# One graph-network kernel: 36 early value gathers with unsplit fp32 messages, and ten of forty logit rows written by VectorE

## The diff under test

- SP: the index loads go ahead of x, the value bias ahead of the small loads; the load of WO0 moves behind the five stores and three aggregated groups, and x is loaded a second time there, because its place is used for gathered values.
- The value projection is made before queries and keys; V is stored accordingly earlier.
- One-hots for the counts are made up to 7 groups ahead (AHEAD) instead of 4, the first group before x arrives.
- POOL gathers the values of 9 groups (EARLY_V) instead of 4 before the logits are there, from then on always nine groups ahead, into 14 slots; the index copies go, and indices are read where they lie.
- ScalarE copies the counts out; the mask is made tile by tile.
- VectorE writes heads 3 and 7 of each tile (10 of 40 rows) into the stage buffers itself; ScalarE writes the other 30.
- Messages and probabilities are not split: TensorE multiplies plain fp32 one-hots with plain fp32 messages, one matmul of 512 columns and one of 8 per chunk and reached tile.
- All loops over groups are written out (no Fori) on TensorE, VectorE, ScalarE and POOL.
- The splitting of WO0 moves into groups 16 and 17 of the edge loop.

```diff
-        STAGE = [at(R_P + 6144, NODES, H0, p=TILE), at(R_W, NODES, H0, p=TILE)]
+        STAGE = [at(R_W + 5000 * n, NODES, H0, p=TILE) for n in range(2)]
+        AHEAD = 7
-        OHR = over("onehot_r", R_Q, [TILE, 2 * HALF, W], f32r)
-        MSGR = over("messages_r", R_W, [TILE, 2 * HALF, 2, D], f32r)
-        PR = over("edge_probs_r", R_O, [TILE, 2, HALF, 2, H0], f32r)
+        OHF = at(R_Q, 2, HALF, W, p=TILE)
+        PROBS = at(R_O, 4, HALF * H0, p=TILE)
-        VG = [at(R_P + HALF * D * r, HALF, D, p=TILE) for r in range(3)] + [at(R_Y, HALF, D, p=TILE)]
+        EARLY_V = 9
+        DVE_HEADS = (3, 7)
+        SLOTS = ([R_X + HALF * D * n for n in range(3)] + [R_P + HALF * D * n for n in range(6)]
+                 + [R_W + HALF * D * n for n in (0, 1, 2, 3, 5)])
+        VG = [at(offset, HALF, D, p=TILE) for offset in SLOTS]
+        def slot_of(group):
+            return group if group < len(SLOTS) else group - len(SLOTS) + 3
...
@@ SP @@
+            load(dst_i[:, :], dst_t, "idx")
+            load(src_i[:, :], src_t, "idx")
             node_transfer(X, rows_view(x), "ld_x")
             load(cols[:, :], cols_d, "cols")
-            load(src_i[:, :], src_t, "idx")
-            load(dst_i[:, :], dst_t, "idx")
             load(WQKV, feat_view(w_qkv), "wqkv")
+            load(ROWS[:, 0, :], rows0.partition_broadcast(TILE), "rows0")
...
             for j in range(NT):
-                sp.wait_ge(sig("stage_ready"), H0 * (j + 1))
+                sp.wait_ge(sig("stage_ready"), (H0 - len(DVE_HEADS)) * (j + 1))
+                sp.wait_ge(sig("stage_ready_dve"), j + 1)
                 node_transfer(lg_v[j], STAGE[j % 2].rearrange("p s h -> p (s h)"), f"stage_stored{j % 2}")
+            for j in range(2):
+                sp.wait_ge(sig(f"stage_stored{j}"), 32 * ((NT + 1 - j) // 2))
+            sp.wait_ge(sig("msg_group_free"), 3)
+            load(WO0, feat_view(w_o0), "wo0")
+            node_transfer(X, rows_view(x), "ld_x")
             sp.wait_ge(sig("agg_done"), 1)
...
@@ POOL @@
+            gather_values(0)
+            A.wait_filled(pool, ("cond",))
+            for key in (("hid",), ("cond",)):
+                A.wait_evacuated(pool, key)
+            pool.wait_ge(sig("cond_parts_ready0"), 1)
+            for group in range(1, EARLY_V):
+                gather_values(group)
             pool.wait_ge(sig("pairs_ready"), 1)
             for j in range(2):
                 pool.wait_ge(sig(f"stage_stored{j}"), 32 * ((NT + 1 - j) // 2))
-            with pool.Fori(0, GROUPS // 4 - 1) as i:
...
+            for group in range(GROUPS):
+                if group >= 4:
+                    pool.wait_ge(sig("edge_logits_ready"), group - 3)
+                gather_logits(group)
+                ahead = group + EARLY_V
+                if ahead < GROUPS:
+                    if ahead >= len(SLOTS):
+                        pool.wait_ge(sig("msg_group_free"), slot_of(ahead) + 1)
+                    gather_values(ahead)
...
@@ ScalarE @@
+            act.wait_ge(sig("counts_done"), 1)
+            for j in range(NT):
+                a.activation(C2[:, j, 0:512], ps[0:TILE, 512 * j:512 * j + 512], ACT.Copy)
+                a.activation(C2[:, j, 512:W], ps[0:TILE, 2560 + 128 * j:2560 + 128 * j + W - 512], ACT.Copy
+                             ).then_inc(sig("counts_ready"), 1)
             for n in range(NT * H0):
                 j, h = divmod(n, H0)
+                if h in DVE_HEADS:
+                    continue
...
+            for group in range(GROUPS):
+                act.wait_ge(sig("edge_logits_ready"), group + 1)
+                if group >= 4:
+                    act.wait_ge(sig("msg_group_free"), group - 3)
+                a.activation(PROBS[:, group % 4, :], sum_ring[:, group % 2, :], ACT.Exp).then_inc(sig("edge_probs_ready"), 1)
+                if group == GROUPS - 4:
+                    one_weight_high("wo0", WO0, 2)
@@ VectorE @@
+            for group in range(AHEAD, GROUPS):
+                onehot_group(group)
...
+                if h in DVE_HEADS:
+                    if h == DVE_HEADS[0] and j >= 2:
+                        dve.wait_ge(sig(f"stage_stored{j % 2}"), 32 * (j // 2))
+                    A.wait_evacuated(dve, ("s", j, h))
+                    dve_chain(dve, v.tensor_scalar(STAGE[j % 2][:, :, h], TEMP[:, n % 3, 0:NODES], -1.0, negm0[:, n % 3:n % 3 + 1],
+                                                   ALU.mult, ALU.add))
+                    if h == DVE_HEADS[-1]:
+                        dve.sem_inc(sig("stage_ready_dve"), 1)
...
+            for group in range(GROUPS):
+                hf, slot = group % 2, slot_of(group)
+                if group >= 2:
+                    dve.wait_ge(sig("msg_group_free"), group - 1)
+                for u in range(HALF):
+                    v.tensor_scalar(OHF[:, hf, u, :], iota16[0:TILE, :], dst_f[:, HALF * group + u:HALF * group + u + 1], None,
+                                    ALU.is_equal)
+                dve.wait_ge(sig(f"logits_gathered{group % 4}"), 16 * HALF * (group // 4 + 1))
+                v.tensor_tensor(sum_ring[:, hf, :], lg_ring[:, group % 4, :],
+                                ATTR[:, 0, HALF * H0 * group:HALF * H0 * (group + 1)], ALU.add).then_inc(sig("edge_logits_ready"), 1)
+                dve.wait_ge(sig("edge_probs_ready"), group + 1)
+                dve.wait_ge(sig(landing(group)[0]), landing(group)[1])
+                for u in range(HALF):
+                    last = v.tensor_tensor(VG[slot][:, u, :].rearrange("p (h d) -> p h d", h=H0),
+                                           VG[slot][:, u, :].rearrange("p (h d) -> p h d", h=H0),
+                                           PROBS[:, group % 4, u * H0:(u + 1) * H0].unsqueeze(2).to_broadcast([TILE, H0, DH0]),
+                                           ALU.mult)
+                last.then_inc(sig("msg_ready"), 1)
+                if group == GROUPS - 3:
+                    one_weight_low(1, WO0, 2)
...
+            dve.wait_ge(sig("ld_x"), 64)
             norm(front, NT, XN, add_rows(A, "o"))
@@ TensorE @@
+            all_rows(A, "v", YT, WQKV[:, :, 2 * D:3 * D], arrived=out_of_psum(A, "t"))
...
-            with pe.Fori(0, GROUPS // 2) as i:
...
+            for group in range(GROUPS):
+                hf, slot = group % 2, slot_of(group)
+                pe.wait_ge(sig("msg_ready"), group + 1)
+                reached = pe.value_load(mask_i[0:1, group:group + 1], min_val=0, max_val=(1 << NT) - 1)
+                for j in range(NT):
+                    with pe.If((reached & (1 << j)) > 0):
+                        for u in range(HALF):
+                            onehot = OHF[:, hf, u, TILE * j:TILE * (j + 1)]
+                            mm(ps[0:TILE, 512 * j:512 * j + 512], onehot, VG[slot][:, u, :], start=False, stop=True, skip_group_check=True)
+                            mm(ps[0:TILE, 2560 + H0 * j:2560 + H0 * (j + 1)], onehot, PROBS[:, group % 4, u * H0:(u + 1) * H0],
+                               start=False, stop=True, skip_group_check=True)
+                group_end("msg_group_free")
```

More of the change, by code:

```diff
@@ L193, in build, with staged_by_act @@
-        PR = over("edge_probs_r", R_O, [TILE, 2, HALF, 2, H0], f32r)
+        OHF = at(R_Q, 2, HALF, W, p=TILE)
+        PROBS = at(R_O, 4, HALF * H0, p=TILE)
         FLAGS = at(R_P + 6144 + NODES * H0, NT, CHUNKS, p=TILE)
-        VG = [at(R_P + HALF * D * r, HALF, D, p=TILE) for r in range(3)] + [at(R_Y, HALF, D, p=TILE)]
+        EARLY_V = 9
+        DVE_HEADS = (3, 7)
+        def staged_by_act(count):
+            return sum(n % H0 not in DVE_HEADS for n in range(count))
+        SLOTS = ([R_X + HALF * D * n for n in range(3)] + [R_P + HALF * D * n for n in range(6)]
+                 + [R_W + HALF * D * n for n in (0, 1, 2, 3, 5)])
@@ L196, in build, with landing @@
+        VG = [at(offset, HALF, D, p=TILE) for offset in SLOTS]
+        def slot_of(group):
+            return group if group < len(SLOTS) else group - len(SLOTS) + 3
+        LATE = 5
+        def landing(group):
+            if group < EARLY_V:
+                return "values_early", 16 * HALF * EARLY_V
+            turn, k = divmod(group - EARLY_V, LATE)
+            return f"values_late{k}", 16 * HALF * (turn + 1)
         HT0 = at(R_V, FF0, W)
@@ L301, in build @@
         PAIRS = [(0, 1), (2, 3), (4,)]
-        A = ring("front", [("t", k) for k in range(FT)]
+        A = ring("front", [("t", k) for k in range(FT)] + [("v", n) for n in range(3)]
                  + [(n, k) for k in range(FT - 1) for n in "qk"]
                  + [("hid",), ("q", FT - 1), ("k", FT - 1), ("cond",)]
-                 + [("v", n) for n in range(3)]
                  + [("s", j, h) for j in range(NT) for h in range(H0)]
@@ L407, in _ @@
             load(ATTR[:, 1, :], attr_b, "attr")
-            load(WO0, feat_view(w_o0), "wo0")
             load(cw1[:, :, :], feat_view(c_w1), "c")
@@ L891, in _, with bank_view, row_bias @@
```

(19 more changed lines are left out.)

224 lines of the change are left out of this document (66 added, 158 removed).

## What the kernel has to compute

```
h = layer_norm(x); q, k, v = split(h @ Wqkv + bqkv);  q *= 512 ** -0.5
a[e, head] = q[src[e]] . k[dst[e]] + attr1[e] + attr2[e]
p = exp(a - max over edges with the same dst);  s = sum of p over them
agg[n] = sum over edges e with dst[e] = n of  v[src[e]] * p[e] / s[n]
x1 = x + agg @ Wo + bo;  x2 = x1 + gelu(layer_norm(x1) @ W1 + b1) @ W2 + b2
```

## Baseline

| what | value |
|---|---|
| median of 3 runs (lowest, highest) | 1493.08 us (1492.35, 1493.74) |
| the profiled execution: its time | 1493.92 us |
| its span, first to last instruction | 1492.1 us, 15704 instructions |
| TensorE busy | 1149.3 us, 77% |
| VectorE busy | 915.8 us, 61% |
| ScalarE busy | 522.6 us, 35% |
| POOL busy | 301.2 us, 20% |
| granted TensorE clock, mean | 0.866 of full speed |
| DMA | 90.98 MB, 61 GB/s in the mean |

### Its profile

How to read it: one execution, slowest core, us unless ns; L and a number is a source line. 1 busy time by engine, 2 the same in 40 slices (tenths; PEclk the granted TensorE clock), 3 DMA queues, 4 the chain that set the end, 5 groups by cost and what they waited for, 6 DMA issues and landing times.

```text
span 1492.1 us, 15704 instructions
## 1 busy us (share of the span) xinstructions
PE 1149.3 (77%) x5598; PEld 899.6 (60%) x5599; DVE 915.8 (61%) x1620; ACT 522.6 (35%) x774; POOL 301.2 (20%) x358
## 2 busy tenths in 40 slices
PE   6987913333435799979988999999988998785884
PEld 4545512222324698769867986788777977533552
DVE  5686645546455735566766576566666665576895
ACT  1201942222122344224522452344432351023781
POOL 1050037777774100010000000000000000112001
PEclk9978955555555899979999999999999999897997
DMA  6050633232230422122101120102010210200001
GB/s 192 0 145 1 223 115 84 65 76 71 70 81 4 156 79 65 56 98 72 43 29 57 39 76 8 50 29 92 23 57 29 88 47 22 62 1 0 1 1 35
DMA packets 47060, 90.98 MB, mean 61 GB/s; under 512 B 17138, under 2 KB 17538, under 8 KB 45721
## 3 DMA queue, kind: packets, MB, share of 16 engines
q1 hardware_dynamic: 26516, 69.12, 14.2%
q0 software_dynamic: 20480, 20.99, 5.8%
HBM read 72.01 MB, written 17.91 MB: 60 GB/s over the span
## 4 chain that ended last, share of the span: by engine, by line
PE 53%; DVE 18%; POOL 11%; issue 8%; ACT 5%; DMA 3%; SPq 1%; DVEq 0%; POOLq 0%; ACTq 0%
PE ps L1500 13%; PE ps L1447 10%; PE ps L1475 9%; POOL arena L536 5%; POOL logit_ring L536 5%; PE ps L1480 4%; PE ps L1637 4%; PE ps L1534 3%; PE ps L1463 3%; DMA logits_scratch<-arena 2%; DVE arena L1402 2%; DVE arena L1401 2%; ACT arena L635 2%; PE ps L1583 1%; DVE arena L1167 1%
## 5 line engine op out<-in xcount | busy, mean ns | idle before, releaser
L1608 PE MATMUL ps<-messages_r,onehot_r 125*125 125x512 f32 x192 | 97.5, 659 | 187.8 <-issue 120.0
L1447 PE MATMUL ps<-arena 125*128 125x314 f32 (+3 forms) x768 | 216.3, 438 | 8.1 <-DVE arena L977 4.1
L522 POOL TENSOR_TENSOR var_eps<-mean_var,ln_consts 125x1 f32<-125x1 f32 x70 | 17.6, 251 | 869.6 <-DVE mean_var L1153 583.5
L1447 PEld LDWEIGHTS ps<-arena 125*128 125x128 f32 (+3 forms) x768 | 136.4, 182 | 78.1 <-DVE neg_max L987 8.4
L1608 PEld LDWEIGHTS ps<-messages_r,onehot_r 125*125 125x125 f32 x192 | 47.5, 306 | 197.8 <-issue 190.8
L1534 PE MATMUL ps<-ident,arena 125*125 125x125 f32 x625 | 80.3, 282 | 27.7 <-ACT arena L822 15.8
L536 POOL DMA_INDIRECT arena<-value_scratch,idx_ring x64 | 94.6, 1479 | 29.2 <-issue 14.6
L1534 PEld LDWEIGHTS ps<-ident,arena 125*125 125x125 f32 x625 | 75.0, 193 | 35.6 <-ACT arena L822 17.8
L536 POOL DMA_INDIRECT logit_ring<-logits_scratch,idx_ring x64 | 82.9, 1296 | 20.2 <-issue 19.2
L1002 DVE TENSOR_TENSOR edge_logits<-logit_ring,arena 125x32 f32<-125x32 f32 x20 | 3.8, 192 | 126.7 <-DMA logit_ring<-logits_scratch,idx_ring 104.5
L1475 PE MATMUL ps<-input_high,weight_high 128*128 128x314 f32 x320 | 72.9, 309 | 1.6 <-DVE weight_low L1137 1.6
(11 more groups left out here) (256 smaller groups left out, 2853.5 us busy)
## 6 DMA issues: line engine op xcount, KB each, us to landing
logits_scratch<-arena SPq DMA_DIRECT2D x5, 2187.5 KB
arena<-in_m_w SPq DMA_DIRECT2D x8, 1024.0 KB, 6.4
arena<-in_w_up SPq DMA_DIRECT2D x4, 1024.0 KB, 5.3
arena<-in_w_down SPq DMA_DIRECT2D x4, 1024.0 KB, 7.6
arena<-in_wq SPq DMA_DIRECT2D x4, 1024.0 KB, 5.4
arena<-in_wk SPq DMA_DIRECT2D x4, 1024.0 KB, 5.3
arena<-in_wv SPq DMA_DIRECT2D x4, 1024.0 KB, 5.4
arena<-in_wo SPq DMA_DIRECT2D x4, 1024.0 KB, 5.5
```

The source lines that it names most:

```text
L1447: last = mm(out_view[:, place:place + HALF_W], w, r[:, lo:lo + HALF_W], start=n == 0, stop=n == len(pairs) - 1)
L1608: mm(ps[0:TILE, 512 * j:512 * j + 512], onehot, MSGR[:, HALF * hf + u, part, :], start=False, stop=True, skip_group_check=True)
```

## On the chip

Run time went down by 4.4%.

The changed kernel takes 1427.90 us (median of 4 runs, 1425.70 to 1433.77) against 1493.41 (1492.35 to 1497.05, 4 runs): a ratio of 0.956, 95% interval 0.953 to 0.960. The forecast was 1435 in a range of 1412 to 1472, and faster with 0.88.

What follows compares the result with a forecast made beforehand. POOL's indirect gathers were taken to bound the edge loop, TensorE taking over from group 11. Gains of 47 (edge loop), 9.4 (counts) and 2 (scores) sum to 58.4: 1493.1 − 58.4 = 1434.7, so 1435 us, range 1412 to 1472.

Steps and rivals of the forecast that it cites:

- The edge loop: First logit gather to end of aggregation: POOL's period 13.26 us for 11 groups, then TensorE binds; 232 instead of 279.1 us.
- The tail: Last nine edge-loop groups, TensorE binding at 2.4 GHz: six of 6.2 us and three of 11.1 make 70.5, with small corrections.
- the upper bound 0.38: Aggregation's 8-column fp32 matmul: nothing at the lower bound, 0.38 us at the upper, both records paying full weight loads; upper taken.
- in the tail it would work 5 of every 6.2 us: TensorE in the last nine edge-loop groups: busy enough to take 2.4 GHz; 1.2 GHz throughout would make them about 127 us.
- the clock falls: Rival, tail: TensorE's waits lower its clock; half the tail at 1.2 GHz gives 1463 us, all 1492; chance 0.16.
- VectorE binds: Rival, tail: VectorE and TensorE alternate, two groups taking at least 6.8 us each; 5 us more, 1440; chance 0.13.
- The count stage: VectorE sets the pace with 13 groups of one-hots left: 124.9 instead of 134.3 us, gain 9.4, ends 5 and 12.
- at about 83 VectorE begins; 13 × 3.03 = 39.4, then 2.4 for TensorE's last group: Count stage: VectorE's remaining one-hot groups at 3.03 us each beside POOL, then TensorE's last group; counts done at 124.9 us.
- The slower rival: TensorE's unrolled code not there in time: a 2.49 us fetch stall per group, 8 us slower, 1501; chance 0.09, 0.08 slower.
- The score stage: Ends at first logit gather: five stores one after another at 9.75 us bind; gain 2 us, ends 4 and minus 4.
- Faster filling saves at most 3 us plus about 1: Score stage: ScalarE writes 30 rows instead of 40; stores already take 48.8 of 51.8 us, plus about 1 at first tile.
- The front: Before the count groups: two index loads pass in front of x on SP's queue, moving everything in front by about 1 us.

Runs made afterwards that it cites:

- The third buffer: The changed kernel with three buffers of fp32 one-hots in the edge loop instead of two, so VectorE may be two groups ahead of TensorE: 1420.33 us (0.952).

## Looking back

### Why the prediction was right, and where it was not

The forecast gains add up to 58.4 us, the measured ones of the three stages to 62.1. The loop gained 6.1 us more than forecast, the counts 6.7 less and the scores 4.3 more: that the total came so close is in part luck.

**The edge loop** (47 forecast, 53.1 measured). The mechanism is the forecast's: POOL's period fell for eleven groups, then TensorE's side took over, and undoing the early gathers gave the time back. Two terms were too high. The period was 12.88 instead of 13.26, since most gathers now take 1.21 us; the eleven took 337.42 − 196.00 = 141.4 us instead of 145.9. And the way from POOL's first logit gather of group 11 to TensorE's first matmul was put at 14.64 us (6.19, 2.75, 3.2 and 2.5) and took 348.94 − 337.42 = 11.5. Of that, 7.3 instead of 6.19 + 2.75 = 8.94 went by until the logits had landed: the 2.75 of the earlier trace rows start at 435.58, where POOL starts to issue the last of the four gathers, so that gather's issue was counted twice. The handover was 1.3 instead of 2.5: the 2.49 came from the loop's last group, where four skipped tests stand ahead of the block; in tile 0 it is 0.90.

**The tail** was right in sum (71.5 forecast, 421.98 − 348.94 = 73.0 measured) by two errors that cancel. The pair of matmuls costs 1.1 us at 2.4 GHz instead of 1.23, since the 8-column one adds about 0.22 and not the upper bound 0.38. But the clock was 0.82, not the 0.9 or more I chose. The step that failed is "in the tail it would work 5 of every 6.2 us": the groups did not come evenly. VectorE may write one-hots only when TensorE has finished the group before the last; its messages then came 0.3 to 0.6 us late for groups 14, 17 and 19, and a handover of 1.6 to 2.6 us followed in the open. So gaps of 2 to 3 us appeared, and after those before groups 14 and 17 the trace shows the lower level. The rivals "the clock falls" and "VectorE binds" came together here. The third buffer took VectorE's waits for TensorE and most of the clock's loss away, but only 2 of 7.7 us of gaps.

**The count stage** (9.4 forecast, 2.7 measured) is where the prediction was wrong, below even its own low end of 5. Its step "at about 83 VectorE begins; 13 × 3.03 = 39.4, then 2.4 for TensorE's last group" is true of VectorE, which was done near 124. But TensorE needs 2.5 us per group of one tile, since the mask's load and its tests take longer than the matmuls; the twenty took 50 us from 81.53, and it was done at 131.5. The sign was in the rows: the 7.07 us that VectorE stood idle before its copy said that TensorE was the late one before the change too. I put it in as an end of 5 us only.

**The slower rival** read the same gap of 0.86 us as evidence against itself. There is a price per group, but of 1.1 us, and the kernel before paid it in its loops just as well (gaps of about 1 us, as the 0.86 in the earlier trace rows), so the change added nothing. The Trainium skill (Runtime: NRT & Kernel Launch, Instruction fetch mechanics) has taken branches wait for pages not yet held; no run here shows such a wait, since looped and written-out groups had the same pace. The Trainium skill (Advanced Engine Details and Errata, Control Flow Timing) gives about 108 ns for a compare-and-branch; a test as this kernel writes it, with the bit masked out of a register first, measured 0.34 to 0.43 us, and the measurement decides.

**The score stage** (2 forecast, 6.3 measured, beyond the end of 4). "Faster filling saves at most 3 us plus about 1" was right of the ten rows, 3.6. But its reason, five stores that "run one after another at 9.75 us" and "bind either way", was not: the stores overlap, and the tiles came 8.6 to 9.9 us apart. VectorE's strided row took 0.80 us, near the lower bound, and ScalarE's 1.41, nearly as before. The other 2.7 us lie in parts that I put at nothing and did not separate.

**The front** came 2.0 us later (first count group at 81.53 instead of 79.52), forecast at about 1.

### What to carry to other kernels

Before a stage's pace is put down to the engine that looks busiest, see who waits for whom at its end: an idle of several microseconds before the last copy names the late one. Here a test on a register was work of the engine's order and was paid in every pass; count tests like instructions. When a bound is lifted, look at the shallowest buffer between the next two engines: where one waits for the other's last group but one, equal mean costs are not enough; here one buffer more took 10 us off the loop.

### What was not expected of the hardware

- A test of one mask bit cost TensorE's order 0.34 to 0.43 us whether its block was entered or skipped, and the load of the mask 0.64; of the 2.3 to 2.8 us that five tests and the load make, 1.4 us of matmuls per count group cover all but about 1.1.
- Stores of 2187.5 KB beside indirect value gathers took 13.5 to 15.6 us instead of 9.8 to 10.0, and the gathers landed 15.9 us after their issue in the median instead of 4.4.
- VectorE wrote a row with a stride of 32 bytes in 0.80 us, ScalarE in 1.41.
- A gap alone does not say what clock follows: after 2.17 us without work the tail's first two records of 512 columns took 2.06 us, with three buffers after 2.65 us they took 1.11, and the whole group stayed at that pace:

```profile
376.14 1.11 PE L1607 MATMUL ps<-arena 125*125 125x512 f32 x2 [2.65 <-issue]
```
